# A gated graph network on one core: transfers of 125 partitions cut into 112 and 13

## The chip, the core and the metric

The kernel runs on one core of a Trainium2 chip. The metric is the device time of one execution in microseconds (us). Before the change it is 4722.07 us, the median of three runs (4720.04 to 4724.56).

A core has five instruction streams that matter here: TensorE (PE, with its weight loads PEld), VectorE (DVE), ScalarE (ACT), GpSimd (POOL) and SyncE (SP). SP only issues transfers. ACT and POOL issue transfers too. All transfers are carried by the core's 16 DMA engines. The streams wait for each other through semaphores; a finished transfer adds 16 to its semaphore.

## What is computed

12500 nodes with 128 features each, 400000 edges sorted by their destination node. Everything is float32.

```python
h = jnp.maximum(_layernorm(x, axis=-1), 0.0)
h = h @ lin_w.T + lin_b
for i in range(3):
    m = h @ weight[i]
    agg = jax.ops.segment_sum(m[src], dst, num_segments=n_nodes)
    h = gru_cell(agg, h, w_ih, w_hh, b_ih, b_hh)
return x + h
```

The GRU cell makes six products of 128 by 128 for a node, two sigmoids, a tanh and a blend with the old h. Destinations are drawn so that low node numbers get the most edges.

## The kernel before

**Tables.** Each node's h lies in DRAM twice: as `state` (features on partitions, float32) and as a row of `table` (three bfloat16 parts of 128 whose sum is the float32 value, 768 bytes). Table rows, rows of x and rows of out are written and read in chunks that put 125 nodes on 125 partitions, several nodes to a partition: 4 nodes a partition in a chunk of 500 (`chunk_rows`, L359), 2 in a unit of 250 (`unit_rows_of`, L364).

**Setup (0 to 234 us).** SP loads dst and src as 125 rows of 3200 integers (L542, L543), then weights and biases (L544 to L551), pads (L554, L558), and stores the first destination of each tile of 128 edges (L560, L561). ACT packs src and dst into one word (L1042, L1044). SP stores that packed list eight times, each shifted by 16 edges, into `edge_rows` (L566, eight stores of 1.6 million bytes). Behind these, in program order on SP, come `tnext` (L568), the bases and lows (L572, L573) and their loads back (L575, L576). DVE and POOL meanwhile look up where each strip of four nodes begins: DVE compares, POOL gathers tile minima (L722, 19 indirect transfers), DVE compares, POOL gathers tiles (L727, 19), DVE waits for `tnext` (L1366) and for the tiles (L1372), compares again (L1373 to L1391), and POOL gathers edge words from `edge_rows` (L736, 36), for which it also waits for all stores of `edge_rows` (L729). DVE then makes keys (L1433 to L1440), PE transposes them, ACT copies them, and SP stores them as `lists_dram` (L589).

**Norm and first linear layer (234 to 389 us).** 25 chunks of 500 nodes: x in by POOL (L716), DVE and ACT norm, PE transposes and multiplies. SP stores each chunk's state (L584) and its table rows (L586).

**Layer 0 (399 to 2361 us).** SP waits for all table rows (L654), loads the whole table into SBUF in seven pieces (L603), and then runs `fused_window` 50 times: each call loads the keys of a window of 128 destinations (L628, L631), stores the finished counts of the window before (L608) and its sums (L613). DVE turns keys into one-hot matrices (L1590), PE multiplies them into counts (L892), ACT copies the counts out (L1130), and PE multiplies counts by table (L872) one window later. Edges of the far nodes go through groups: POOL gathers table rows (L751), PE multiplies by one-hots (L860), DVE adds (L1537). Then `all_units` runs the GRU on 50 units of 250 nodes. On ACT a unit's order is: sigmoids (L1157), the store of table rows of the unit before last (L1192, `store_unit`), the first bfloat16 part (L1177), the store of state (L1178), tanh (L1164), the second part (L1185), the next load of state (L1145). Units are 20 unrolled and 30 in a hardware loop.

**Layers 1 and 2 (2361 to 4726 us).** The counts are loaded back window by window (L648, seven pieces) and multiplied by the table (L916), beside the gathered groups. The GRU units (L935 to L948 on PE) are threaded between these, except the last three of a layer. In layer 1 they store table rows (L1192) and state, in layer 2 they load rows of x (L1152) and store rows of out (L1194).

Of the kernel before, what the change touches and what calls it, by code (L numbers as in the profile page):

```python
# [29 lines left out]
def build(nc, x, src, dst, lin_wT, lin_b, weightT, w_ihT, w_hhT, b_ih, b_hh, out, NODES, EDGES, LAYERS):  # L30
# [9 lines left out]
    P = 128  # L40
# [6 lines left out]
    QR = 125  # L47
    TQ = TILES // QR
    GQ = TQ // TG
    WIN = 128  # L50
# [100 lines left out]
    with ctx:  # L151
# [385 lines left out]
        with nc.Block() as block:  # L537
# [3 lines left out]
            def _(sp):  # L541
                sp.dma_start(dst_rows, dst.rearrange("(q n) -> q n", q=QR)).then_inc(s_dst, 16)  # L542
                sp.dma_start(src_rows, src.rearrange("(q n) -> q n", q=QR)).then_inc(s_src, 16)  # L543
# [19 lines left out]
                sp.wait_ge(s_packed, 2)  # L563
                for i in range(SHIFTS):
                    at = i * REGION * P + (P - i * GRAIN)
                    sp.dma_start(edges[at:at + EDGES].rearrange("(q n) -> q n", q=QR), packed).then_inc(s_rows, 16)  # L566
# [6 lines left out]
                sp.dma_start(lows_dram, lo[:, :]).then_inc(s_lo_st, 16)  # L573
                sp.wait_ge(s_lo_st, 32)
# [40 lines left out]
                def fused_window(ws, w, r0, i):  # L615
# [4 lines left out]
                    for h in range(2):  # L620
# [30 lines left out]
                for stage in range(1, LAYERS + 1):  # L651
                    if stage == 1:
                        for k in range(SLOTS):
                            sp.wait_ge(s_rS[k], 16 * CITER)  # L654
                    else:
                        for k in range(2):
                            sp.wait_ge(s_urS[k], 16 * (UNITS // 2) * (stage - 1))
# [21 lines left out]
            def _(pool):  # L679
# [49 lines left out]
                pool.wait_ge(s_rows, 16 * 2 * SHIFTS)  # L729
# [25 lines left out]
                for layer in range(LAYERS):  # L755
                    if layer == 0:
                        for k in range(SLOTS):
                            pool.wait_ge(s_rS[k], 16 * CITER)
                    else:
                        for k in range(2):  # L760
                            pool.wait_ge(s_urS[k], 16 * (UNITS // 2) * layer)
# [277 lines left out]
            def _(act):  # L1039
                words = packed.bitcast(i16).rearrange("q (n c) -> q n c", c=2)  # L1040
                act.wait_ge(s_dst, 16)
                nc.scalar.copy(words[:, :, 1], dst_rows).then_inc(s_packed, 1)  # L1042
                act.wait_ge(s_src, 16)
# [24 lines left out]
                def rows_hi(it, k, u, stage):  # L1068

                    act.wait_ge(s_rT, u + 1)  # L1070
                    wait_past(act, s_rS[k], (it + stage * CITER) * 16)
# [98 lines left out]
                def unit_hi(layer, u, d, c):  # L1170
# [5 lines left out]
                    wait_past(act, s_urS[c % 2], d * 80 + 16 * (c // 2 + layer * (UNITS // 2)))  # L1176
# [10 lines left out]
                def store_unit(layer, u, d, c):  # L1187
# [109 lines left out]
                for k in range(2):  # L1297
                    act.wait_ge(s_urS[k], 16 * (UNITS // 2) * LAYERS)
# [5 lines left out]
            def _(dve):  # L1304
# [10 lines left out]
                dve.wait_ge(s_dst, 16)  # L1315
# [32 lines left out]
                dve.wait_ge(s_src, 16)  # L1348
# [325 lines left out]
                def unit_rest_of(layer, d, c):  # L1674

                    v = d * BODY + (c + layer * UNITS)
                    if layer == LAYERS - 1:
# [3 lines left out]
                        dve.wait_ge(s_urS[k], d * 80 + 16 * (c // 2 + layer * (UNITS // 2)))  # L1681
# [143 lines left out]
```

## Time and profile before

| | us |
|---|---|
| median of three runs | 4722.07 |
| the profiled execution | 4727.89 |
| its span, first to last instruction | 4726.2 |
| PE busy | 4150.7 |
| POOL busy | 2931.5 |
| DVE busy | 2276.1 |
| ACT busy | 1106.4 |

The rest of this document reads one profiled execution. The span is its time from the first to the last instruction, and 1.7 us lie around it. The page of the profile gives busy time per engine, a strip of 40 slices, the DMA queues, the chain of work that ended last (followed back from the last instruction), the costliest groups of instructions, and the kinds of transfers. The trace behind it answers narrower questions: the timeline of one engine, who waited for whom, the chain in a stretch, and busy shares in windows. A DMA share is the mean busy share of the 16 DMA engines. In the chain, "issue" is time in which the engine waited for nothing that the profile shows, and a name with q (SPq, ACTq) is the engine's queue of issuing instructions.

### The profile page before, as it was taken

How to read it: one execution, taken by the hardware profiler on the slowest of the kernel's cores; microseconds unless marked ns; L12 is line 12 of the kernel's file. 1: busy time of each engine (PE TensorE's matmuls, PEld its weight loads, DVE VectorE, ACT ScalarE, POOL GpSimd, SP SyncE). 2: the span in 40 equal slices, each digit the busy share in tenths (PEclk: the TensorE clock that was granted, in tenths of full speed). 3: DMA queues.
4: the chain of work that ended last, by engine and by line, in shares of the span. 5: the costliest groups of instructions: out<-in, count | busy, mean ns of one | idle time of the engine just before them, and what ended most of it. 6: DMA issues, size and time to landing. Idle time of an engine off the chain costs nothing.

```text
span 4726.2 us, 86815 instructions
## 1 busy us (share of the span) xinstructions
PE 4150.7 (88%) x29913; PEld 2791.5 (59%) x29913; DVE 2276.1 (48%) x4771; ACT 1106.4 (23%) x2235; POOL 2931.5 (62%) x2905
## 2 busy tenths in 40 slices
PE   2163789988899999998879999999987999999998
PEld 1131345555566666666656666666664676667666
DVE  2365999887777566565812322222231222222223
ACT  4141123333344444444500111111110000000001
POOL 3301776888866555550077777777756777777776
PEclk9956999999999999999989999999998999999999
DMA  3154233444454455454498878787859888778785
GB/s 138 60 155 134 70 103 117 141 142 142 147 174 167 171 180 188 174 177 144 133 297 245 245 237 243 236 242 230 246 170 292 243 245 237 235 236 240 226 243 170
DMA packets 389352, 899.74 MB, mean 190 GB/s; under 512 B 93465, under 2 KB 242586, under 8 KB 381094
## 3 DMA queue, kind: packets, MB, share of 16 engines
q1 hardware_dynamic: 193032, 555.11, 34.3%
q0 software_dynamic: 133968, 275.85, 21.8%
q10 hardware_dynamic: 62000, 64.02, 4.8%
q8 instruction: 230, 3.77, 0.3%
q14 instruction: 122, 1.00, 0.1%
HBM read 660.96 MB, written 233.75 MB: 189 GB/s over the span
## 4 chain that ended last, share of the span: by engine, by line
PE 69%; DVE 12%; issue 5%; DMA 4%; SPq 4%; POOL 3%; ACT 2%; ACTq 1%; DVEq 1%; POOLq 0%
PE pair L916 32%; PE ps_misc L872 15%; PE sums L860 8%; PE pair L892 7%; DVE oh_s L1590 5%; POOL rows_s L751 2%; DVE ol_s L1590 2%; PE pair L935 2%; PE pair L936 2%; SPq L648 1%; SPq L566 1%; DMA rows_s<-table,idx 1%; DMA onehot_s<-mins_dram 1%; SPq L603 1%; PE pair L939 1%
## 5 line engine op out<-in xcount | busy, mean ns | idle before, releaser
L751 POOL DMA_INDIRECT rows_s<-table,idx x2700 | 2837.8, 1051 | 1513.7 <-issue 803.9
L916 PE MATMUL pair<-parts_s,win_s 128*128 128x384 bf16 x9800 | 1693.8, 330 | 28.0 <-DMA win_s<-counts 28.0
L916 PEld LDWEIGHTS pair<-parts_s,win_s 128*128 128x128 bf16 x9800 | 961.2, 99 | 637.6 <-DMA win_s<-counts 30.6
L892 PE MATMUL pair<-oh_s,ol_s 128*128 128x392 bf16 (+1 forms) x4286 | 711.5, 300 | 163.3 <-DVE oh_s L1590 147.4
L1590 DVE TENSOR_TENSOR oh_s<-iota_w,keys 128x1568 bf16<-128x1568 f16 (+2 forms) x751 | 818.0, 1089 | 0.0
L1537 DVE TENSOR_TENSOR aggT<-aggT,sums 128x128 f32 x540 | 154.1, 285 | 1073.7 <-PE sums L860 1031.7
L860 PE MATMUL sums<-onehot_s,rows_s 128*128 128x128 bf16 x8100 | 550.9, 221 | 112.5 <-DMA rows_s<-table,idx 79.5
L892 PEld LDWEIGHTS pair<-oh_s,ol_s 128*128 128x128 bf16 x4286 | 376.4, 98 | 401.7 <-DVE oh_s L1590 171.3
L860 PEld LDWEIGHTS sums<-onehot_s,rows_s 128*128 128x128 bf16 x8100 | 504.5, 99 | 182.8 <-issue 94.1
L1590 DVE TENSOR_TENSOR ol_s<-iota_w,keys 128x512 bf16<-128x512 f16 (+3 forms) x751 | 402.3, 536 | 316.1 <-PE pair L892 311.9
L1130 ACT CAST win_s<-pair 128x784 bf16<-128x784 f32 x400 | 313.4, 814 | 622.7 <-PE pair L892 622.7
L872 PE MATMUL ps_misc<-parts_s,win_s 128*128 128x384 bf16 x2450 | 449.9, 326 | 0.0
L872 PE MATMUL ps_misc<-parts_s,aggT 128*128 128x384 bf16 x2450 | 444.0, 327 | 0.5 <-DVE dout L1548 0.5
L1130 ACT CAST aggT<-pair 128x784 bf16<-128x784 f32 x400 | 315.2, 814 | 493.1 <-PE pair L892 492.9
L1157 ACT ACTIVATE oh_s<-pair,brz 128x250 f32<-128x250 f32 x300 | 124.2, 465 | 1167.8 <-PE pair L936 1166.8
L872 PEld LDWEIGHTS ps_misc<-parts_s,aggT 128*128 128x128 bf16 x2450 | 239.5, 98 | 152.2 <-issue 3.7
L872 PEld LDWEIGHTS ps_misc<-parts_s,win_s 128*128 128x128 bf16 x2450 | 238.9, 98 | 150.8 <-issue 1.2
L1523 DVE TENSOR_TENSOR onehot_s<-iota_b,relT 128x640 bf16<-128x640 bf16 x540 | 263.6, 489 | 16.9 <-DVE raw L1682 15.6
L1114 ACT CAST idx<-src_near 128x5 int32 (+1 forms) x540 | 96.5, 196 | 442.4 <-DVE raw L1682 230.0
L935 PE MATMUL pair<-aggT,comb 128*128 (+1 forms) x600 | 185.4, 391 | 14.8 <-DMA aggT<-dense_dram 12.1
L1654 DVE SCALAR_TENSOR_TENSOR ol_s<-pair,bhh,oh_s 128x250 f32<-128x250 f32 x150 | 71.3, 476 | 244.0 <-ACT oh_s L1157 216.5
L936 PE MATMUL pair<-oh_s,whh_sb 128*128 128x250 f32 x600 | 178.1, 379 | 0.0
(175 smaller groups left out, 2111.4 us busy)
## 6 DMA issues: line engine op xcount, KB each, us to landing
win_s<-counts SPq DMA_DIRECT2D x700, 448.0 KB, 5.0
counts<-win_s SPq DMA_DIRECT2D x25, 3136.0 KB
counts<-aggT SPq DMA_DIRECT2D x25, 3136.0 KB
rows_s<-table,idx POOLq DMA_INDIRECT x2700
parts_s<-table SPq DMA_DIRECT2D x21, 1344.0 KB, 14.3
oh_s<-state ACTq DMA_DIRECT2D x150, 125.0 KB, 2.5
table<-raw ACTq DMA_DIRECT2D x100, 187.5 KB
edge_rows<-win_s SPq DMA_DIRECT2D x8, 1562.5 KB
```

Source lines behind the costliest of these rows:

```text
L751: pool.indirect_dma_start(rows[:, k, j, :], None, table, bass.IndirectOffsetOnAxis(ap=idx[:, k, j:j + 1], axis=0)).then_inc(s_got[k], 16)
L860: t = nc.tensor.matmul(sums[BANK[k]][:, 0:WIN], rows[:, k, j, part * P:(part + 1) * P], onehot[:, k, j * P:(j + 1) * P], start=(j == 0 and ...
L872: t = nc.tensor.matmul(ps_misc[:, 0:PARTS * P], windows[o][:, b, :], parts[:, b, :], start=(b == 0), stop=(b == BLOCKS - 1))
L892: t = nc.tensor.matmul(pair[m % 2][:, j * 512 + at:j * 512 + at + n], ol_s[:, buf, q, :], oh_s[:, buf, q * n:(q + 1) * n], start=first, st ...
L916: t = nc.tensor.matmul(bank[:, 0:PARTS * P], window[:, b, :], parts[:, b, :], start=(b == 0), stop=(b == BLOCKS - 1))
L935: nc.tensor.matmul(to, comb[:, layer, g * P:(g + 1) * P], a, start=True, stop=False)
L936: t = nc.tensor.matmul(to, whh_sb[:, g * P:(g + 1) * P], h, start=False, stop=True)
L1130: nc.scalar.copy(windows[o][:, :, m * 2 * SUB:(m + 1) * 2 * SUB].rearrange("p b (u d) -> p b u d", u=2), pair[m % 2][:, :].rearrange("p (u ...
L1157: t = nc.scalar.activation(unit_rz[:, c % 2, g, :], ps_rz[:, g * 256:g * 256 + UN], ACT.Sigmoid, bias=brz[:, g:g + 1])
L1523: nc.vector.tensor_tensor(onehot[:, k, :].rearrange("p (t h c) -> p t h c", t=TG, c=2), iota_b[:, :].rearrange("p (h c) -> p h c", c=2).un ...
L1537: nc.vector.tensor_tensor(at, at, sums[BANK[k]][:, 0:WIN], ALU.add).then_inc(s_taken, 1)
L1590: return nc.vector.tensor_tensor(to.rearrange("p t (h c) -> p t h c", c=2), iota.rearrange("p (h c) -> p h c", c=2).unsqueeze(1).broadcast ...
```

## The change

Every direct transfer of 125 partitions in the list below is issued as two: partitions 0 to 111 (`QCUT = 112`) and partitions 112 to 124.

- the loads of dst and src (L542, L543)
- the eight stores of `edge_rows` (L566)
- the 25 stores of table rows in the norm stage (L586)
- the 100 stores of table rows in layers 0 and 1 (L1192) and the 50 stores of out (L1194)

Waits on their semaphores count 32 for a pair where they counted 16. Loads of x are left as they are.

Two steps of SP are also moved. In the setup, `tnext`, the bases and the lows now come before the stores of `edge_rows`. At the start of layer 0, the loads of the keys of windows 0 and 1 (`load_keys`, cut out of `fused_window`) now come before the seven loads of the table.

```diff
+    QCUT = QR // 16 * 16
-                sp.dma_start(dst_rows, dst.rearrange("(q n) -> q n", q=QR)).then_inc(s_dst, 16)
-                sp.dma_start(src_rows, src.rearrange("(q n) -> q n", q=QR)).then_inc(s_src, 16)
+                for to, rows_of, loaded in ((dst_rows, dst, s_dst), (src_rows, src, s_src)):
+                    for a, z in ((0, QCUT), (QCUT, QR)):
+                        sp.dma_start(to[a:z, :], rows_of.rearrange("(q n) -> q n", q=QR)[a:z, :]).then_inc(loaded, 16)
...
+                sp.wait_ge(s_min_st, 32)
+                sp.dma_start(tnext, mins_dram.rearrange("a b -> (a b)")[1:TILES + 1].rearrange(
+                    "(q g) -> q g", g=TQ)).then_inc(s_next, 16)
+
+                sp.wait_ge(s_lo, 1)
+                sp.dma_start(bases_dram, lo_i[:, :]).then_inc(s_lo_st, 16)
+                sp.dma_start(lows_dram, lo[:, :]).then_inc(s_lo_st, 16)
                 sp.wait_ge(s_packed, 2)
                 for i in range(SHIFTS):
                     at = i * REGION * P + (P - i * GRAIN)
-                    sp.dma_start(edges[at:at + EDGES].rearrange("(q n) -> q n", q=QR), packed).then_inc(s_rows, 16)
-                sp.wait_ge(s_min_st, 32)
-                sp.dma_start(tnext, mins_dram.rearrange("a b -> (a b)")[1:TILES + 1].rearrange(
-                    "(q g) -> q g", g=TQ)).then_inc(s_next, 16)
-
-                sp.wait_ge(s_lo, 1)
-                sp.dma_start(bases_dram, lo_i[:, :]).then_inc(s_lo_st, 16)
-                sp.dma_start(lows_dram, lo[:, :]).then_inc(s_lo_st, 16)
+                    for a, z in ((0, QCUT), (QCUT, QR)):
+                        sp.dma_start(edges[at:at + EDGES].rearrange("(q n) -> q n", q=QR)[a:z, :],
+                                     packed[a:z, :]).then_inc(s_rows, 16)
...
-                            sp.dma_start(chunk_rows(table, c), hrow[:, k, :]).then_inc(s_rS[k], 16)
+                            for a, z in ((0, QCUT), (QCUT, CP)):
+                                sp.dma_start(chunk_rows(table, c)[a:z, :], hrow[a:z, k, :]).then_inc(s_rS[k], 16)
...
+                def fused_window(ws, w, r0, i):
+
+                    if ws >= 2:
+                        load_keys(ws, w, i)
                     if ws >= 1:
-                        store_counts(1 - o, w - 1)
+                        store_counts(1 - ws % 2, w - 1)
...
                         if stage == 1:
+                            sp.wait_ge(s_lists, 16)
+                            load_keys(0, 0, 0)
+                            load_keys(1, 1, 0)
                             for h in range(PIECES):
                                 load_parts(h, 0)
-                            sp.wait_ge(s_lists, 16)
                             build_loops(sp, fused_window)
...
                     if layer < LAYERS - 1:
-                        act.dma_start(unit_rows_of(tables[(layer + 1) % 2], u), unit_rows[:, k, :]).then_inc(s_urS[k], 16)
+                        for a, z in ((0, QCUT), (QCUT, CP)):
+                            act.dma_start(unit_rows_of(tables[(layer + 1) % 2], u)[a:z, :], unit_rows[a:z, k, :]).then_inc(
+                                s_urS[k], 16)
                     else:
-                        act.dma_start(unit_rows_of(out, u), unit_out[:, k, 0:UJ * P]).then_inc(s_urS[k], 16)
+                        for a, z in ((0, QCUT), (QCUT, CP)):
+                            act.dma_start(unit_rows_of(out, u)[a:z, :], unit_out[a:z, k, 0:UJ * P]).then_inc(s_urS[k], 16)
```

## Rows read from the trace of the kernel before

**Rows 1.** Page, parts 1 (busy time) and 4 (chain by engine)

```profile
PE 4150.7 (88%) x29913; PEld 2791.5 (59%) x29913; DVE 2276.1 (48%) x4771; ACT 1106.4 (23%) x2235; POOL 2931.5 (62%) x2905
...
PE 69%; DVE 12%; issue 5%; DMA 4%; SPq 4%; POOL 3%; ACT 2%; ACTq 1%; DVEq 1%; POOLq 0%
```

**Rows 2.** Chain of waits, first 400 us: start, us, what

```profile
1.35 27.78 DMA aggT<-in_src
...
51.01 12.39 SPq L566
...
87.56 49.01 DMA onehot_s<-mins_dram
...
389.46 9.04 DMA table<-parts_s
```

**Rows 3.** Windows: stretch, us, busy by engine, PEclk, DMA share, GB/s

```profile
100.00:133.00 33.00, 0.00 (x0) 0.00 (x0) 0.00 (x0) 0.00 (x0) 0.00 (x0) 1.00 0.31 133
...
399.00:427.00 28.00, 0.00 (x0) 0.00 (x0) 5.88 (x2) 0.00 (x0) 14.29 (x15) 0.50 1.05 309
```

**Rows 4.** Timeline, setup: start, us, engine, line, operation, tiles, count

```profile
13.21 10.86 SPq L550 DMA_DIRECT2D bih<-in_b_ih  x1
...
17.30 3.75 ACT L1042 CAST win_s<-aggT 125x3200 int16<-125x3200 int32 x1 [15.12 <-DMA aggT<-in_dst]
...
26.42 0.18 DVE L1337 CAST parts_s<-parts_s 128x19 int32<-128x19 f32 x1
...
27.83 3.50 SPq L558 DMA_DIRECT2D edge_rows<-onehot_s  x8
...
31.71 0.30 SPq L561 DMA_DIRECT2D mins_dram<-oh_s  x1
...
34.45 1.36 POOL L722 DMA_INDIRECT rows_s<-mins_dram,parts_s  x1 [27.04 <-DMA mins_dram<-oh_s]
...
69.52 0.94 POOL L727 DMA_INDIRECT win_s<-in_dst,parts_s  x1 [8.88 <-DVE parts_s L1363]
...
91.98 0.94 POOL L727 DMA_INDIRECT win_s<-in_dst,parts_s  x1 [0.30 <-issue]
...
137.31 1.42 DVE L1373 CAST rows_s<-win_s 128x2432 f32<-128x2432 int32 x1
...
147.65 0.94 POOL L736 DMA_INDIRECT aggT<-edge_rows,parts_s  x1 [54.72 <-DVE parts_s L1391]
```

**Rows 5.** Page, part 6: DMA issues, KB each, us to landing

```profile
lists_dram<-parts_s SPq DMA_DIRECT2D x1, 2304.0 KB, 7.0
...
state<-oh_s ACTq DMA_DIRECT2D x100, 125.0 KB, 3.4
```

**Rows 6.** Timeline, SP and DVE, last table store to first window

```profile
398.78 27.87 SPq L603 DMA_DIRECT2D parts_s<-table  x7
...
405.80 0.49 DVE L1523 TENSOR_TENSOR onehot_s<-iota_b,relT 128x640 bf16<-128x640 bf16 x1
...
426.69 4.50 SPq L628 DMA_DIRECT2D raw<-lists_dram  x1
...
433.30 0.44 SPq L628 DMA_DIRECT2D raw<-lists_dram  x1
...
437.08 1.16 DVE L1584 COPY keys<-raw 128x448 f16<-128x448 f16 x4 [30.79 <-DMA raw<-lists_dram]
```

**Rows 7.** Chain, gate units of layer 0, loop part

```profile
2232.29 0.29 ACTq L1192
...
2235.55 0.29 ACTq L1192
```

**Rows 8.** Waits, gate units of layer 0: us in total, times, longest

```profile
ACT raw L1177 <- DMA table<-raw: 19.1, 21, 1.8
```

**Rows 9.** Chain by line, 2600 to 3500 us (layer 1)

```profile
by line: PE pair L916 66.9%; PE sums L860 12.5%; PE pair L935 3.8%; PE pair L936 3.6%; POOL rows_s L751 3.2%; issue 3.2%; PE pair L940 1.8%; PE pair L939 1.8%; PE ps_misc L948 1.2%; PE pair L924 0.9%; DMA rows_s<-table,idx 0.7%; ACT oh_s L1
```

**Rows 10.** Waits, 2440 to 3520 us (layer 1)

```profile
POOL rows_s L751 <- ACT idx L1114: 29.4, 37, 6.1
```

More of the change, by code:

```diff
@@ L561, in _ @@
                 sp.dma_start(mins_dram[QR:QR + 1, :], big[:, :]).then_inc(s_min_st, 16)
-                sp.wait_ge(s_packed, 2)
-                for i in range(SHIFTS):
-                    at = i * REGION * P + (P - i * GRAIN)
-                    sp.dma_start(edges[at:at + EDGES].rearrange("(q n) -> q n", q=QR), packed).then_inc(s_rows, 16)
                 sp.wait_ge(s_min_st, 32)
@@ L573, in _ @@
                 sp.dma_start(lows_dram, lo[:, :]).then_inc(s_lo_st, 16)
+                sp.wait_ge(s_packed, 2)
+                for i in range(SHIFTS):
+                    at = i * REGION * P + (P - i * GRAIN)
+                    for a, z in ((0, QCUT), (QCUT, QR)):
+                        sp.dma_start(edges[at:at + EDGES].rearrange("(q n) -> q n", q=QR)[a:z, :],
+                                     packed[a:z, :]).then_inc(s_rows, 16)
                 sp.wait_ge(s_lo_st, 32)
@@ L653, in _ @@
                         for k in range(SLOTS):
-                            sp.wait_ge(s_rS[k], 16 * CITER)
+                            sp.wait_ge(s_rS[k], 32 * CITER)
                     else:
                         for k in range(2):
-                            sp.wait_ge(s_urS[k], 16 * (UNITS // 2) * (stage - 1))
+                            sp.wait_ge(s_urS[k], 32 * (UNITS // 2) * (stage - 1))
                     with sp.If(wide):
@@ L757, in _ @@
                         for k in range(SLOTS):
-                            pool.wait_ge(s_rS[k], 16 * CITER)
+                            pool.wait_ge(s_rS[k], 32 * CITER)
                     else:
                         for k in range(2):
-                            pool.wait_ge(s_urS[k], 16 * (UNITS // 2) * layer)
+                            pool.wait_ge(s_urS[k], 32 * (UNITS // 2) * layer)
                     with pool.If(wide):
@@ L1040, in _ @@
                 words = packed.bitcast(i16).rearrange("q (n c) -> q n c", c=2)
-                act.wait_ge(s_dst, 16)
+                act.wait_ge(s_dst, 32)
                 nc.scalar.copy(words[:, :, 1], dst_rows).then_inc(s_packed, 1)
-                act.wait_ge(s_src, 16)
+                act.wait_ge(s_src, 32)
                 nc.scalar.copy(words[:, :, 0], src_rows).then_inc(s_packed, 1)
@@ L1070, in rows_hi @@
                     act.wait_ge(s_rT, u + 1)
-                    wait_past(act, s_rS[k], (it + stage * CITER) * 16)
+                    wait_past(act, s_rS[k], (it + stage * CITER) * 32)
                     nc.scalar.copy(part_of(k, 0), ps_rows[0:CP, :].rearrange("p (j n) -> p j n", j=CJ)).then_inc(s_hi, 1)
@@ L1175, in unit_hi @@
                     act.wait_ge(s_urT, d * BODY + (c + layer * UNITS + 1))
-                    wait_past(act, s_urS[c % 2], d * 80 + 16 * (c // 2 + layer * (UNITS // 2)))
+                    wait_past(act, s_urS[c % 2], d * 160 + 32 * (c // 2 + layer * (UNITS // 2)))
                     nc.scalar.copy(unit_part(c, 0), ps_unit[0:CP, 0:UJ * P].rearrange("p (j n) -> p j n", j=UJ)).then_inc(s_uhi, 1)
@@ L1314, in _ @@
                 dve.sem_inc(s_xused, SLOTS)
[L1315 removed]
+                dve.wait_ge(s_dst, 32)
                 nc.vector.tensor_copy(dst_f, dst_rows).then_inc(s_dstf, 1)
@@ L1347, in _ @@
                                         ALU.subtract).then_inc(s_rel, 1)
-                dve.wait_ge(s_src, 16)
+                dve.wait_ge(s_src, 32)
                 dve.wait_ge(s_packed, 2)
@@ L1680, in unit_rest_of @@
                         dve.wait_ge(s_ux[c % 2], d * 80 + 16 * (c // 2 + 1))
-                        dve.wait_ge(s_urS[k], d * 80 + 16 * (c // 2 + layer * (UNITS // 2)))
+                        dve.wait_ge(s_urS[k], d * 160 + 32 * (c // 2 + layer * (UNITS // 2)))
                         nc.vector.tensor_tensor(unit_out[:, k, 0:UJ * P], ps_unit[0:CP, 0:UJ * P], unit_x[:, c % 2, :],
```

6 lines of the change are left out of this document (3 added, 3 removed).

## The prediction

> **What bounds the kernel now.** I read the page first. PE is busy 88% of the span and carries 69% of the chain; SP's queue and DMA carry 4% each [rows 1]. An average like that hides a setup in which PE does next to nothing, so the next view is the chain of the first 400 us. There the long pieces are transfers: src lands after 27.78 us, SP sits in issue after issue of L566 for 12.39 us and the like, `tnext` takes 49.01 us, and the last table store of the norm stage takes 9.04 us [rows 2]. The third view asks what these transfers cost the DMA engines. From 100 to 133 us only stores of `edge_rows` move, and the DMA share is 0.31 at 133 GB/s [rows 3]. That is 5 of 16 engines (0.3125), each at 26.6 GB/s. From 399 to 427 us the table is loaded on 128 partitions, and the share is 1.05 at 309 GB/s [rows 3]. So a transfer of 125 partitions works 5 engines with 25 rows each, one of 128 works all of them. Last I read the timeline around each wait, and the chain in the GRU units and in layer 1.
>
> A page's rule fits this: the Trainium skill, "DMA: Bandwidth & Descriptors", section "Why a DMA increments its semaphore by 16 and not by 1", takes the largest number up to 16 that divides the partition count. That gives 5 for 125, 16 for 112 and 13 for 13, and the trace agrees on the 5. Another line of that page speaks against the change, and is weighed among the rivals.
>
> **The loads of dst and src.** dst lands 16.4 us after its issue at 0.89 [rows 4], src 12 us after dst [rows 2, 4]. 25 rows of 12.8 kB at 26.6 GB/s are 12.0 us, so 4.4 us are fixed. Cut in two, an engine gets 7 rows and at most one more: 8 rows are 3.8 us, if 112 and 13 spread over all engines. No row shows a 112 or a 13; the bound above is that the 13 rows stay on one engine, 20 rows, 9.6 us. I take 3.8 because 128 spreads. dst then lands at 9.1 and src at 12.9. ACT packs dst in 3.75 us and src in as much [rows 4], done at 16.7.
>
> **The start of POOL's gathers.** L722 starts at 34.45, 2.4 us after SP issued the minima [rows 4]. SP was late: it sat 10.86 us in L550, behind the large loads, and the pads took 3.50 us more [rows 4]. With 3.2 million bytes gone by 13 us I let SP reach the minima at 20.6 instead of 32.0, and the gathers start at 23.0, 11.5 us early. DVE's index for them, ready at 26.6 [rows 4], moves with dst to 18.5, and bounds the gain at 15.5. If SP stays slow the gain is 0.
>
> **The rest of setup.** From L722 to L727 are 35.1 us, the 19 issues of L727 take 23.4 us (69.52 to 92.92) [rows 4], so they end at 81.5. Today the tiles are there long before `tnext` lands at 136.6 [rows 2], because SP issues `tnext` only behind eight stores. Moved ahead of them it lands near 26. It costs the stores a wait of 2.4 us for the minima and three issues; they are then issued at 24. The stores: eight times 8 rows are 31 us, at 337 GB/s (the store of 2304 KB on 128 partitions in 7.0 us [rows 5]) 38 us, at twice that 76 us. The last two end at 62 and 100. What is late next is the last tile gather: 3.5 us of landing (estimate, the L736 gathers behave so) gives 85.0. From L1373 to L736 are 10.3 us [rows 4]. L736 starts at 95.3 instead of 147.65: **52.3 us saved**. The stores would decide only beyond 71 us, that is below 180 GB/s. Ends: 40 if SP stays slow, 58 if the index bounds and one stall of 2 us goes too. From L736 to the last table store, 242 us, DVE, PE and ACT pass work to each other; SP's 25 extra issues lie in its waits, cost nothing there, and would cost 0.3 us a chunk without that cover.
>
> **The start of layer 0.** The last table store lands after 9.04 us [rows 2]. 25 rows become 8; a store of 125 KB on 128 partitions lands in 3.4 us [rows 5], so 4 us, between 3.4 and 9. SP then issued seven table loads for 27.87 us, and only then the keys, where L628 sat 4.50 us more; the first keys came to DVE at 437.08 [rows 6]. With keys first SP needs about 0.4 and 1.9 us for each of two pairs, and from 433.30 to 437.08 are 3.8 us for the second: 6.1 us in all, keys at 400. With the 4.50 us stall they come at 404. DVE is done with its own start at 406.3 [rows 6], after 11 us of idle that the profile gives no reason for. I take 404: **33 us saved**, 29 to 37. The table loads are not gone: their 28 us now lie beside window 0, where DVE and PE need only keys, and PE needs the table a window later. Without that cover all 28 us would return. Late next is DVE, which is the chain through window 0.
>
> **The GRU units of layer 0.** Here the change costs. The chain of a unit in the loop goes through ACT's queue: L1192 (0.29 us), L1178, tanh, four steps of DVE, and again L1192 3.26 us later [rows 7]. A second issue stands ahead of L1177, L1178 and the tanh, and DVE waits for that tanh. It costs 0.29 us and 0.04 between issues, and in the loop up to 0.13 more for its address. 50 units at 0.33 are 16.5 us. Ends: 10 if only the 30 loop units pay, 20 at 0.40. Faster landing gives little back: ACT waited for table stores 21 times, 19.1 us in all [rows 8], but mostly beside the wait for PE; 0.5 us. **16 us lost.**
>
> **Layers 1 and 2.** L916 and L860 make 79% of the chain, POOL's gathers 3% [rows 9]. The 100 extra issues on ACT lie beside PE's matmuls and cost nothing. Without that cover they would delay the indices that POOL waits for: 37 waits, 29.4 us [rows 10]; 9 longer by 0.33 are 3 us. Lighter load on five DMA engines may give up to 8 back. I take 0. In the last units of each layer PE has ended, and two more issues of 0.33 each stand in the chain: **1 us lost**.
>
> **The sum.** 52.3 + 33 - 16 - 1 = 68.3. The span of 4726.2 becomes 4657.9, the profiled execution of 4727.89 becomes 4659.6. That execution is 5.8 us above the median of 4722.07, so the forecast for the median is 4654. Its ends: 58 + 37 - 10 + 8 = 93 saved and 40 + 29 - 20 - 4 = 45, both unlikely at once; 85 to 50 is 4637 to 4672.
>
> **Rivals.** First, the 13 rows run on one engine. Then each store of `edge_rows` is 20 rows, 9.6 us, eight are 77 us, and with the later dst they end near 110. L736 follows them: 38 us saved instead of 52. With 31 at the start of layer 0 and 17 lost it is 4670. For it: no row shows a transfer of few large rows. Against it: 25 of 125 rows on an engine is an even cut.
>
> Second, cutting does not spread anything: the parts follow each other at the rate of one transfer. Then only the two moved steps gain. The stores start at 33 as now and end near 131, so the setup gives 17 us, the start of layer 0 gives 28, and the units lose 16: 4693. For it speaks no row; against it the 0.31 beside 1.05 [rows 3]. The Trainium skill, "DMA: Bandwidth & Descriptors", section "Rules for kernel authors", says of two transfers to disjoint partition halves "Don't bother": both halves already spray over all 16 engines. Its halves are whole ones; the share of 0.31 says that 125 partitions do not spray.
>
> Third, slower than before: ACT's queue becomes what layers 1 and 2 wait for. There are 150 extra issues on ACT. At 0.33 us each, all on the path, they cost 50 us, still under the 85 saved. The point of decision is 0.57 us on the path for each; at 0.9 they would cost 135 and the kernel would take 4772. For it speaks that issues do wait when the DMA engines are behind, as SP's did in L550 and L566 [rows 2, 4], and that POOL already waits for ACT's indices [rows 10], against it that POOL holds three groups of indices ahead and PE carries the chain [rows 9].
>
> **Chances.** The forecast's case has 0.75, one engine for 13 rows 0.1, no spreading 0.08, slower 0.03, and 0.04 are left for gains that shrink for a reason I don't see (two thirds of that still faster). The range of 8 in 10 takes the main case and the first rival: 4634 to 4680. About 0.2% (9 us) is what a measurement of this kernel can tell from no change: faster 0.95, same 0.02, slower 0.03.
>
> **What would show it.** Setup: stores of `edge_rows` over by 65 us with a DMA share near 0.9, SP's minima near 20, L736 at 95. The first keys on DVE about 17 us after the last table store rather than 48. Units of layer 0: a period of 3.6 us in the loop rather than 3.26, and two L1192 in the chain. Layer 1 as long as before. Wrong would be: a DMA share of 0.3 in the stores, L736 right behind the last store, or POOL waits on L1114 that grow.

## The result, and the profile after

The changed kernel takes 4670.6 us (median of 4 runs, 4667.4 to 4673.4) where the kernel before, run beside it, takes 4723.3 (4 runs, 4720.0 to 4724.7). The ratio is 0.9889, interval 0.9872 to 0.9906: 1.1% faster. The forecast was 4654. The profiled execution took 4672.9 us, its span is 4671.2, so between the two profiles 55.0 us went where 68.3 were forecast.

Line numbers of the changed file are higher: by 2 to 5 in most of SP's part (10 at the stores of `edge_rows`, L576), and by 12 to 15 elsewhere. POOL's three sets of gathers are L734, L739 and L748 (L722, L727, L736 before), the unit store is L1205 (L1192), the keys' copy L1599 (L1584). They are called the first, second and third set of gathers below.

The page, parts 1 and 4, answering to [rows 1]. SP's and DMA's parts of the chain fall from 4% each to 2%, and PE's share grows only because the span is shorter:

```profile
PE 4152.5 (89%) x29913; PEld 2791.6 (60%) x29913; DVE 2278.3 (49%) x4771; ACT 1106.0 (24%) x2235; POOL 2941.1 (63%) x2905
...
PE 70%; DVE 13%; issue 6%; POOL 3%; ACT 3%; SPq 2%; DMA 2%; ACTq 1%; DVEq 1%; POOLq 0%
```

To see where the 55 us are, the span is cut at four instructions that both traces have: the issue of the last table store of the norm stage, the first copy of keys on DVE, the load of the dense sums ahead of layer 0's GRU units, and the first table load of layers 1 and 2. Starts in us, from the timelines:

| | before | after | difference of the stage | forecast |
|---|---|---|---|---|
| last table store issued | 389.5 | 344.8 | -44.6 | -52.3 |
| first keys on DVE | 437.1 | 356.1 | -36.4 | -33 |
| dense sums loaded | 2178.7 | 2097.4 | -0.3 | 0 |
| layer 1 begins | 2360.8 | 2305.2 | +25.7 | +16 |
| layer 2 begins | 3545.3 | 3488.8 | -0.9 | 0 |
| end | 4726.2 | 4671.2 | +1.5 | +1 |

Setup first. The windows view of the stretch in which the stores of `edge_rows` run (stretch, us, busy by engine, PEclk, DMA share, GB/s), against the share of 0.31 in [rows 3]:

```profile
30.00:58.00 28.00, 21.41 (x54) 9.47 (x53) 3.39 (x3) 23.44 (x54) 16.38 (x18) 1.00 0.99 301
```

All 16 engines are full. The eight stores carry 12.8 MB, which at 301 GB/s is 43 us (an estimate from this row), so that they end near 66 rather than at 130. The timeline of setup, answering to [rows 4] (start, us, engine, line, operation; in brackets the idle time before it and its releaser):

```profile
10.85 1.83 DVE L1331 CAST aggT<-aggT 125x3200 f32<-125x3200 int32 x1 [10.70 <-DMA aggT<-in_dst]
...
20.61 0.30 SPq L563 DMA_DIRECT2D mins_dram<-oh_s  x1
...
23.02 35.66 SPq L576 DMA_DIRECT2D edge_rows<-win_s  x16
...
22.89 2.95 POOL L734 DMA_INDIRECT rows_s<-mins_dram,parts_s  x1 [15.47 <-DMA mins_dram<-oh_s]
...
50.62 0.94 POOL L734 DMA_INDIRECT rows_s<-mins_dram,parts_s  x1 [0.30 <-issue]
...
65.69 0.65 DVE L1374 TENSOR_TENSOR rows_s<-rows_s,parts_s 128x475 f32<-128x475 f32 x1 [32.23 <-DMA rows_s<-mins_dram,parts_s]
...
68.51 0.94 POOL L739 DMA_INDIRECT win_s<-in_dst,parts_s  x1 [16.95 <-DVE parts_s L1378]
...
93.40 1.43 DVE L1388 CAST rows_s<-win_s 128x2432 f32<-128x2432 int32 x1 [25.04 <-DMA win_s<-in_dst,parts_s]
...
103.75 0.94 POOL L748 DMA_INDIRECT aggT<-edge_rows,parts_s  x1 [11.84 <-DVE parts_s L1406]
```

SP reaches the minima at 20.6 and POOL starts at 22.9, both as forecast. L748 is released by DVE, not by a store. But its start is 103.75 and not 95.3, and the rows say where most of these 8.5 us went: the last of the 19 gathers L734 is issued at 50.62, and DVE has them at 65.69. They needed 15.1 us to land. Before, the last was issued at 59.70 and DVE went on at 66.71, 7.0 us.

The start of layer 0, SP and DVE, answering to [rows 6]:

```profile
344.83 0.82 SPq L591 DMA_DIRECT2D table<-parts_s  x2
348.87 0.42 SPq L633 DMA_DIRECT2D raw<-lists_dram  x1
...
352.15 7.71 SPq L608 DMA_DIRECT2D parts_s<-table  x3
...
350.26 5.39 DVE L1746 MEMSET aggT<- 128x6400 f32 x1 [5.59 <-issue]
355.69 0.49 DVE L1538 TENSOR_TENSOR onehot_s<-iota_b,relT 128x640 bf16<-128x640 bf16 x1
356.09 1.35 DVE L1599 COPY keys<-raw 128x448 f16<-128x448 f16 x4
```

The store lands in 4.0 us, the keys are asked for at 348.9, ahead of the table loads, and the copy of keys has no wait for them: it follows DVE's own start. From the last table store to the first keys are 11.3 us, 47.6 before.

The chain in the gate units of layer 0, answering to [rows 7], with a whole unit between two pairs of stores:

```profile
2164.11 0.34 ACTq L1205
2164.47 0.04 ACTq L1205
2164.57 0.03 issue
2164.60 0.34 ACTq L1205
...
2165.11 0.36 ACTq L1190
2165.47 0.05 issue
2165.51 0.51 ACT ol_s L1176
2166.05 0.43 DVE oh_s L1679
...
2167.30 0.43 DVE raw L1712
...
2167.87 0.34 ACTq L1205
```

Two L1205 stand in the chain ahead of L1190 and the tanh, and the unit takes 3.76 us (3.86 for its neighbour), not 3.26. From the start of the first issue to the start of the second are 0.49 us: 0.34 of issue and 0.15 of small steps between them, taken here as the register work for the address: in the unrolled units, whose addresses are constants, they are 0.02 to 0.04. The first issue itself costs 0.34, 0.29 before [rows 7].

Waits of layer 1 (2440 to 3470 us), answering to [rows 10]:

```profile
POOL rows_s L763 <- ACT idx L1126: 21.8, 34, 4.1
```

POOL waits less for ACT's indices than before (29.4 us, 37 times), not more.

### The profile page after: what moved, and what is told of

It reads as the page before. It is cut to its first block, busy times and chain, and to the rows that moved or that the text cites. A ratio compares the mean times of both kernels' runs of the same rounds, so it can differ in the third digit from the quotient of the medians.

```text
span 4671.2 us, 87270 instructions
## 1 busy us (share of the span) xinstructions
PE 4152.5 (89%) x29913; PEld 2791.6 (60%) x29913; DVE 2278.3 (49%) x4771; ACT 1106.0 (24%) x2235; POOL 2941.1 (63%) x2905
## 3 DMA queue, kind: packets, MB, share of 16 engines
q1 hardware_dynamic: 193872, 555.11, 35.1%
## 4 chain that ended last, share of the span: by engine, by line
PE 70%; DVE 13%; issue 6%; POOL 3%; ACT 3%; SPq 2%; DMA 2%; ACTq 1%; DVEq 1%; POOLq 0%
PE pair L928 32%; PE ps_misc L884 15%; PE sums L872 8%; PE pair L904 8%; DVE oh_s L1605 6%; DVE ol_s L1605 2%; PE pair L947 2%; POOL rows_s L763 2%; PE pair L948 2%; SPq L658 1%; ACTq L1205 1%; PE pair L951 1%; PE pair L952 1%; POOL aggT L748 1%; DMA win_s<-counts 1%
## 5 line engine op out<-in xcount | busy, mean ns | idle before, releaser
L947 PE MATMUL pair<-aggT,comb 128*128 (+1 forms) x600 | 185.5, 391 | 15.1 <-DMA aggT<-dense_dram 12.4
```

Of the source, the lines that this page charges most:

```text
L947: nc.tensor.matmul(to, comb[:, layer, g * P:(g + 1) * P], a, start=True, stop=False)
```

## The experiments

Each kernel ran on one chip with the kernel before beside it, and its ratio is to that. A kernel with one run is read by its trace rather than by its time. Diffs are against the changed kernel unless said otherwise; numbers of the waits that follow the count of transfers are left out.

### The unit stores whole again

```diff
                     if layer < LAYERS - 1:
-                        for a, z in ((0, QCUT), (QCUT, CP)):
-                            act.dma_start(unit_rows_of(tables[(layer + 1) % 2], u)[a:z, :], unit_rows[a:z, k, :]).then_inc(
-                                s_urS[k], 16)
+                        act.dma_start(unit_rows_of(tables[(layer + 1) % 2], u), unit_rows[:, k, :]).then_inc(s_urS[k], 16)
```

The stores of the output likewise.

> The changed kernel, with the 150 stores of the GRU units (table rows in layers 0 and 1, rows of out in layer 2) whole again, 125 partitions each; all else as changed. Theory: the second issue on ACT costs 0.58 us a unit in the loop of layer 0 (period 3.84 against 3.26) and 0.47 in the unrolled units. The period then returns to 3.26, the stretch from the load of the dense sums to the first table load of layer 1 shrinks from 207.8 us to about 182, and the time falls by 25 us against the changed kernel, to about 4645; layers 1 and 2 stay as long as they are. Rival: the longer units come from the earlier start or from crowded DMA engines, not from the issues; then the period stays near 3.8 and the time near 4670.

Measured: 4641.0 us (4 runs, 4638.9 to 4646.1), ratio 0.9826 [0.9810, 0.9843] to before; the intervals of this and of the changed kernel do not touch. The stretch from the dense sums to layer 1 falls from 207.8 to 181.5 us, 182.1 before. Its chain in the loop:

```profile
2142.17 0.29 ACTq L1204
...
2145.48 0.29 ACTq L1204
```

The period is back to 3.3 us and the issue to 0.29. The cut of the unit stores costs 26 us by the stretch. (The medians lie 29.6 us apart; the rest is outside it, above all in the setup, where this execution's third set of gathers starts 4.8 us earlier.) What it buys is the end of ACT's waits for the landing of a store (18.0 us in 22 waits here, 19.1 in 21 in [rows 8], none in the changed kernel), but these lay mostly beside other waits, and the stretch grew all the same.

### The 13 rows first

```diff
-                        for a, z in ((0, QCUT), (QCUT, CP)):
+                        for a, z in ((QCUT, CP), (0, QCUT)):
```

in both stores of a unit.

> The changed kernel with the two parts of each GRU unit's store in the other order: 13 partitions first, then 112. In the changed kernel the first issue (112) takes 0.32 us and the second (13) takes 0.42. Theory A: an issue of 13 partitions is dearer in itself; then the first takes 0.42 and the second 0.32. Theory B: an issue that directly follows another is dearer; then the first takes 0.32 and the second 0.42 again. The time is the same in either case, about 4671.

Measured: 4667.2 us (one run), stretch 207.4 us against 207.8. The unrolled units of the changed kernel (first fence, 112 then 13) and of this one (second, 13 then 112):

```profile
2296.53 0.32 ACTq L1205
2296.88 0.42 ACTq L1205
```

```profile
2289.23 0.32 ACTq L1205
2289.59 0.36 ACTq L1205
```

Neither theory holds cleanly. Whichever part is second costs more than the first, and the 13 rows 0.06 us more in that place. The order of the parts is worth nothing that can be measured; the count of issues is what costs.

### The stores of edge_rows in two halves

```diff
                 for i in range(SHIFTS):
+                    if i == SHIFTS // 2:
+                        sp.wait_ge(s_rowgot, 16 * SC)
                     at = i * REGION * P + (P - i * GRAIN)
```

> The changed kernel, with SP waiting, after four of the eight shifted stores of the packed list, until the first 19 gathers (tile minima) have landed. Theory: the 15 us that the last of these gathers took to land (50.6 to 65.6 us) are the queue of the stores on all 16 DMA engines. With half the stores done by about 42 us they land near 54, the second set of gathers starts near 57 and not 68.5, and the gathers of edge words (the third set) near 95 and not 103.75: 8.5 us saved. The second half of the stores is done near 74, beside the second set. Rival: the gathers are slow to land by themselves (descriptors made by POOL), then they land near 65 as before and nothing is saved, or the stores end later and hold the third set.

Measured: 4666.0 us (one run), L748's instruction starts at 96.7 instead of 103.8. DVE and the DMA share:

```profile
53.83 0.65 DVE L1376 TENSOR_TENSOR rows_s<-rows_s,parts_s 128x475 f32<-128x475 f32 x1 [20.43 <-DMA rows_s<-mins_dram,parts_s]
...
86.32 1.43 DVE L1390 CAST rows_s<-win_s 128x2432 f32<-128x2432 int32 x1 [29.81 <-DMA win_s<-in_dst,parts_s]
```

```profile
57.00:75.00 18.00, 8.49 (x17) 3.53 (x16) 0.00 (x0) 9.06 (x15) 13.73 (x15) 0.90 1.01 292
```

With the first half of the stores out of the way when the last gathers are issued (50.55), these land in 3.3 us rather than 15: full DMA engines had held them up. Then the second half of the stores fills the engines from 57 on, and the second set of gathers, whose last is issued at 79.11, lands after 7.2 us instead of 2.4. So 4.8 us are given back in the second set. The four other kernels whose setup is cut like the changed one's (the unit stores whole, the 13 rows first, the keys late, the norm stores whole) start the third set between 99.0 and 100.9; the changed kernel's own profile, at 103.8, is later than all of them, for no reason that the profile shows. Beside these four the halves are worth 2 to 4 us, beside that profile 7. By the clock the gain can't be told from noise: 4666.0 is one run, and the changed kernel's four go from 4667.4 to 4673.4.

### The keys behind the table loads again

```diff
                         if stage == 1:
+                            for h in range(PIECES):
+                                load_parts(h, 0)
                             sp.wait_ge(s_lists, 16)
                             load_keys(0, 0, 0)
                             load_keys(1, 1, 0)
-                            for h in range(PIECES):
-                                load_parts(h, 0)
```

> The changed kernel with the keys of windows 0 and 1 loaded behind the seven table loads again, as before the change. Theory: the first keys wait for 28 us of table loads, so the first copy of keys on DVE comes 39 us after the issue of the last table store of the norm stage and not 11.3 us; the time rises by 28 us to about 4699. Rival: DVE's start (its clearing of the sums, done 10.9 us after that store) or later work hides part of it; then it rises by less than 20.

Measured: 4697.1 us (one run). The timeline, SP and DVE:

```profile
346.25 27.55 SPq L608 DMA_DIRECT2D parts_s<-table  x7
373.85 4.50 SPq L633 DMA_DIRECT2D raw<-lists_dram  x1
...
384.54 1.16 DVE L1599 COPY keys<-raw 128x448 f16<-128x448 f16 x4 [30.97 <-DMA raw<-lists_dram]
```

From the last table store (341.60) to the first keys are 42.9 us, 11.3 with the move. In this stage the move of the key loads ahead of the seven table loads is worth 31.7 us, more than half of what the whole change brings, and not one partition is cut for it. The whole time rises by less, 26.5 us beside the median of the changed kernel and 24.2 beside its profiled span: this execution's last table store was issued 3.2 us earlier, and its last layer took 3.1 us less. That is below the 28 of the theory and above the 20 of the rival. The stall of 4.50 us in the first issue behind the table loads is there to the hundredth.

### The stores of edge_rows whole

```diff
-                    for a, z in ((0, QCUT), (QCUT, QR)):
-                        sp.dma_start(edges[at:at + EDGES].rearrange("(q n) -> q n", q=QR)[a:z, :],
-                                     packed[a:z, :]).then_inc(s_rows, 16)
+                    sp.dma_start(edges[at:at + EDGES].rearrange("(q n) -> q n", q=QR), packed).then_inc(s_rows, 16)
```

> The changed kernel with the eight stores of the packed list whole again (125 partitions each), still behind the load of the next tile's minima. Theory: whole stores run on 5 of the 16 DMA engines and take 12.2 us each, so they move from 23 to about 123 us at a DMA share near 0.31. The gathers of tile minima are no worse off than with all engines busy, but the gathers of edge words wait for the last store: they start near 125 us and not 99 to 104, and the time rises by 21 to 26 us, to about 4693. Rival: the moved load alone was worth the gain, the split of these stores nothing; then they start near 104 at the latest and the time stays near 4670.

Measured: 4696.8 us (one run). The third set of gathers waits for the stores:

```profile
127.57 1.09 POOL L746 DMA_INDIRECT aggT<-edge_rows,parts_s  x1 [44.22 <-DMA edge_rows<-win_s]
```

The cut of these eight stores is worth 24 us beside the changed kernel's profile and 27 to 29 beside the four others; the time rises by 26 us. While they ran on five engines, the first set of gathers came to DVE at 57.1, and at 60.9 to 65.7 while they ran on sixteen; its last issue is near 50.4 in all.

### The same stores cut after 96 rows

```diff
-                    for a, z in ((0, QCUT), (QCUT, QR)):
+                    for a, z in ((0, 96), (96, QR)):
```

Both parts are there and the bytes are the same; the second has 29 rows.

> The changed kernel with the eight stores of the packed list cut at 96 and not at 112: 96 and 29 partitions. Theory by the divisor: 96 rows spread over 16 engines, 6 each, but 29 has no divisor up to 16 other than 1, so 29 rows follow each other on one engine. That engine has 35 rows a store, 16.8 us at 26.6 GB/s, 134 us for eight; the gathers of edge words start near 160 us, 60 us later than in the changed kernel, and the time is near 4728. Rival: rows spread evenly whatever their number; then 29 rows make 2 an engine, 8 rows in all as with 112 and 13, and the time is that of the changed kernel, near 4670.

Measured: 4741.5 us (one run), 20 us more than the kernel before.

```profile
171.56 0.94 POOL L748 DMA_INDIRECT aggT<-edge_rows,parts_s  x1 [87.15 <-DMA edge_rows<-win_s]
```

```profile
60.00:140.00 80.00, 10.87 (x32) 5.73 (x32) 15.68 (x55) 6.19 (x10) 17.92 (x19) 0.59 0.30 99
145.00:165.00 20.00, 0.00 (x0) 0.00 (x0) 0.00 (x0) 0.00 (x0) 0.00 (x0) 0.50 0.06 27
```

The second row settles it. SP has issued everything by 139 us and no other engine works, yet the stores run on until 170 us, at a DMA share of 0.06 and 27 GB/s. One engine of 16 is a share of 0.0625, and 26.6 GB/s was one engine's rate in the forecast. That engine carries the 29 rows and 6 of the 96: 35 rows of 12.8 kB, eight times, 3.58 MB, which from 23 to 170 us is 24 GB/s. So it is not the cut that spreads the rows, but the counts on its two sides. The Trainium skill, "DMA: Bandwidth & Descriptors", section "Why a DMA increments its semaphore by 16 and not by 1", takes the largest divisor up to 16, which is 1 for 29. The trace agrees. The advice of the same page against two transfers to disjoint partition halves ("Rules for kernel authors") gives as its reason that both halves use all 16 engines anyway. For these 125 partitions that reason is missing, and the cut into 112 and 13 pays: a share of 0.99 and not 0.31.

### The norm stage's table stores whole

```diff
-                            for a, z in ((0, QCUT), (QCUT, CP)):
-                                sp.dma_start(chunk_rows(table, c)[a:z, :], hrow[a:z, k, :]).then_inc(s_rS[k], 16)
+                            sp.dma_start(chunk_rows(table, c), hrow[:, k, :]).then_inc(s_rS[k], 16)
```

> The changed kernel with the 25 stores of table rows in the norm stage whole again. Theory: the last of these stores lands after 9 us and not 4.0, and SP's first key load, POOL's gathers and DVE's start all wait for it; the first copy of keys comes near 16 us after that store is issued, not 11.3 to 11.8, and the time rises by 5 us. The norm stage itself keeps its 6.1 us a chunk either way. Rival: DVE's idle time ahead of its clearing of the sums (11 us before the change, 5.6 after) has nothing to do with these stores; then the keys still come at 11.5 to 12 us.

Measured: 4675.7 us (one run).

```profile
342.15 0.29 SPq L590 DMA_DIRECT2D table<-parts_s  x1
349.80 0.41 SPq L632 DMA_DIRECT2D raw<-lists_dram  x1
```

```profile
351.02 5.39 DVE L1745 MEMSET aggT<- 128x6400 f32 x1 [9.03 <-issue]
```

From the third gathers to the last table store are 241.2 us, with the stores cut 241.1: the 25 extra issues cost nothing there, as forecast. At the end SP's first key load, which waits for the whole store, comes 7.65 us after its issue and not 4.04, 3.6 us later, and the keys come 14.7 us after that issue instead of 11.3. DVE's idle time ahead of its memset, to which the profile gives no releaser, grows with the landing (11 us before, 9.0 here, 5.6 in the changed kernel and 5.5 to 6.3 in all others with this store cut). Why it does is open.

### tnext behind the stores again

SP's wait for the minima, the load of `tnext` and the two stores that follow it stand behind the loop over `SHIFTS` again, where they stood before.

> The changed kernel with the load of the next tile's minima, the bases and the lows issued behind the eight cut stores again, as before the change. Theory: once the stores are done near 62 us, that load lands near 65, still ahead of the tiles that DVE needs at 88 to 93, so the gathers of edge words start at 99 to 104 as in the changed kernel, and the time stays near 4668: this move is worth nothing beside the cut. Rival: DVE waits for it ahead of the tiles, and the three transfers behind the stores crowd the gathers; then the gathers of edge words start 5 us or more later.

Measured: 4670.4 us (one run). `tnext` comes at 72.6 and the tiles after it:

```profile
72.57 0.19 DVE L1382 TENSOR_TENSOR onehot_s<-oh_s,onehot_s 125x25 f32<-125x25 f32 x1 [9.23 <-DMA onehot_s<-mins_dram]
...
89.17 1.43 DVE L1388 CAST rows_s<-win_s 128x2432 f32<-128x2432 int32 x1 [15.80 <-DMA win_s<-in_dst,parts_s]
```

Once the stores are cut, moving `tnext` ahead of them is worth nothing: 16.6 us remain until the tiles land.

### The unit stores cut alone

The same edit of L1192's store and of the output's, made on the kernel before, and nothing else of the change.

> The kernel before with one part of the change alone: the 150 stores of the GRU units cut into 112 and 13, all else as before. Theory: the stretch from the load of the dense sums to layer 1 grows from 182.1 to 208 us, layers 1 and 2 keep their length, and the time is 26 us above before: slower by 0.55%, near 4748. Rival: in the changed kernel the longer units were due to something else; then the time stays within 0.2% of before.

Measured: 4751.2 us (4 runs, 4748.4 to 4755.5) against 4720.7, ratio 1.0063 [1.0046, 1.0080]: 0.6% slower. The stretch grows from 182.1 to 209.6 us, layer 1 by 4 us, the last layer shrinks by 2.5. This part of the change is a loss with or without the others.

### The stores of layer 0's units issued by SP, whole

SP does nothing in the stretch of the units. All 150 stores of the units are whole again, and in layer 0 they move from ACT's queue to SP's. A third edit is in the setup. There SP waits for the first set of gathers after the fifth store of `edge_rows`, not after the fourth as in the halves above.

```diff
                 for i in range(SHIFTS):
+                    if i == 5:
+                        sp.wait_ge(s_rowgot, 16 * SC)
...
+                def store_units(d, last):
+
+                    for i in range(BODY):
+                        u, e, c = unit_in_order(d, i)
+                        sp.wait_ge(s_urC, e * BODY + (c + 1))
+                        sp.dma_start(unit_rows_of(tables[1], u), unit_rows[:, c % 2, :]).then_inc(s_urS[c % 2], 16)
...
                             sp.dma_start(aggT[:, 0:ND], dense_dram).then_inc(s_aggL, 16)
+                            units_in_order(sp, store_units)
...
-                            if begun >= 2:
+                            if begun >= 2 and stores:
                                 store_unit(layer, *before(i, 2))
...
-                            all_units(layer)
+                            all_units(layer, False)
```

> The changed kernel with three edits: all 150 stores of the GRU units are whole again; in layer 0 they are issued by SP, which has nothing else to do there, and not by ACT; and SP waits after five of the eight stores of the packed list until the first 19 gathers have landed. Theory: without any store issue on ACT the period of a unit in the loop of layer 0 falls to what DVE and the tanh need, 3.07 us as in the unrolled units before the change, so the stretch from the load of the dense sums to layer 1 is 182 - 6 = about 176 us; the setup gains 3 us. The time is near 4632, 8 us under that with whole stores on ACT (4641). Rival: the store is then bound by SP's wait or by landing on 5 engines, and the stretch stays at 182 or grows.

Measured: 4637.4 us (4 runs, 4633.6 to 4642.8), ratio 0.9815 [0.9799, 0.9832]. The stretch takes 181.6 us, no less than with ACT's whole stores (181.5). The chain:

```profile
2218.78 3.45 DMA table<-raw
...
2228.21 3.37 DMA table<-raw
```

With the issue gone from ACT's queue, the next bound is the landing of the store, which frees the buffer that ACT writes: the rival. ACT waits for it 32 times, 28.1 us in all. The time is 3.6 us below that with whole stores on ACT (4641.0), and it can't come from the stretch; the third set of gathers starts at 94.8 here and at 99.0 there.

### The same, cut into 112 and 13

```diff
+                        for a, z in ((0, QCUT), (QCUT, CP)):
+                            sp.dma_start(unit_rows_of(tables[1], u)[a:z, :], unit_rows[a:z, c % 2, :]).then_inc(s_urS[c % 2], 16)
```

in place of the whole store in `store_units`; the stores that ACT still issues stay cut.

> The changed kernel with every store cut as there, but the cut stores of layer 0's GRU units issued by SP instead of ACT, and with the wait of SP after five of the eight stores of the packed list. With whole stores on SP (units_by_sp) ACT waited 28.1 us for their landing, which took 3.4 us, and the stretch from the load of the dense sums to layer 1 stayed at 181.6 us. Theory: cut stores land about 1.5 us sooner, so these waits go, and with no issue on ACT the period is 3.07 us or a little more everywhere: the stretch is 173 to 176 us, the time about 4632. In layers 1 and 2 the cut stores stay on ACT and cost nothing beside PE, as in the changed kernel. Rival: SP's own way from DVE's last step to the landing (its wait, two issues of 0.8 us in all) takes what the cut gains; then it stays at 181 and the time at 4640.

Measured: 4627.9 us (4 runs, 4625.2 to 4636.4), ratio 0.9805 [0.9789, 0.9821]. It is the fastest of all, 0.85% below the changed kernel by the two ratios. Two edits share this: the issuing queue, read in the stretch of the units, and SP's wait in the setup. The stretch takes 176.1 us, at the upper end of the theory, and the third set of gathers starts at 95.3: with five stores ahead and three behind, the first set lands in 6.6 us and the second in 2.4. Chain and waits of the units:

```profile
2220.94 0.51 ACT ol_s L1187
2221.47 0.43 DVE oh_s L1692
...
2224.01 0.51 ACT ol_s L1187
```

```profile
ACT raw L1200 <- DMA table<-raw: 1.9, 3, 0.7
```

The period is 3.07 us and no issue stands in it: DVE's steps and the tanh are all. Here the cut pays, because an idle queue bears its issues and the landing was what the unit waited for.

## Why the prediction was right or wrong

**What bounds, and the spreading.** Right. The share went from 0.31 to 0.99, the stores were over near 66 (forecast 62), and the cut after 96 rows, where the stores ended at a share of 0.06, shows the count of engines as the cause. The second rival (no spreading) is out.

**The first rival gave 4670, and the median is 4671, but its mechanism isn't what happened.** With 13 rows on one engine the third gathers would follow the stores at 110; they follow DVE at 103.8. The run with 29 rows on one engine shows what the rival would look like: a share that falls to 0.06 and a third set of gathers that waits for a store. The rival's time came about because two terms missed by 8 and 10 us; a time that fits proves no cause.

**The loads of dst and src.** Half right: dst landed at 10.85, between the forecast 9.1 and 17.2 before, src at 18.4 rather than 12.9. It mattered little; the gathers' start was set by the minima, and the stores were issued at 23.0 (forecast 24).

**The start of POOL's gathers.** Right: minima at 20.6, start at 22.9 (forecast 20.6 and 23.0). That it came right to a tenth is luck. The bytes of dst and src were not gone by 13 us (src landed at 18.4), and the pads took longer than before (7.6 us for L556 and L560, 4.9 for L554 and L558 before); the two bias loads took 7.0 us instead of 13.1.

**The rest of setup.** Here a step failed. The prediction took the 35.1 us from the first to the second set of gathers over unchanged, and in them the landing of 7.0 us. But the same change fills the engines with stores just then, and the gathers landed 15.1 us after the last issue (10.6 to 12.2 in the other kernels with the stores cut). That is 8.1 us in this execution, and 3.6 to 5.2 in the four others. The 19 issues took 27.7 us from first to last instead of 25.3, 2.5 more. Together 10.6, of which 2.0 came back, since the second set landed 1.5 us after the end of its last issue and not 3.5. So L748 started at 103.8, at 99 to 101 in the other kernels, rather than at 95.3. Halving the stores and leaving them whole both move this landing (3.3 and 6.7 us), so its cause is shown.

The 2.5 us are not the stores' doing: with whole stores the 19 issues take 27.4 us as well. They lie in the first two issues of the set, 2.95 and 4.19 us where they took 1.36 and 3.30. The second ends 0.8 us after a 3.49 us pass of DVE (L1368, L1353 before) in these two traces and in that with whole stores, so POOL may have waited for DVE there; this wasn't tried.

The prediction counted when the stores end but not whom they hold up while they run. What followed it, 242 us, was right (241.1). The prediction moved `tnext` so that it would not be late, and gave this no price of its own; beside the cut it was worth nothing.

**The start of layer 0.** Right in place, 3 us better than forecast: 36.4 instead of 33. The two steps add up: the cut stores alone shorten the stage from 47.6 to 42.9 us (the run with the keys late), the move from there to 11.3. What bound in the end was another thing than forecast. The prediction put the keys at 404 by a stall of 4.50 us in the first key load; there was none (0.42). It left DVE's own start at 406.3; that start is what the first keys followed, and it came 5.5 us sooner after the issue of the last table store, all of it by DVE's shorter idle time (5.6 us, 11.1 before). The 28 us of table loads did stay beside window 0: the build of layer 0 took 1741.3 us, 1741.6 before.

**The GRU units of layer 0.** The mechanism was right, the term was too small: 25.7 us instead of 16, beyond its end of 20. The second issue was priced at 0.33 us in the chain. In the loop the second issue costs 0.34, its address 0.15 and the first issue 0.05 more, together about 0.55 by the periods (3.81 on average against 3.26); in the unrolled units 0.47 (3.54 against 3.07). 30 times 0.55 and 20 times 0.47 are 26 us. The prediction named 0.13 for the address and didn't put it into its value. It also took the price of an issue over from the one of 125 rows that it had, 0.29; the first of the two, 112 rows, took 0.32 to 0.34, and the 13 rows behind it 0.42 in the unrolled units. Whether the count of engines makes an issue dearer wasn't tried.

**Layers 1 and 2.** Right: -0.9 and +1.5 us, both within what these layers differ by from one kernel's trace to the next (3 to 5 us), and POOL's waits for indices shrank. The third rival is out as well: the price of an issue did come to 0.55 us, near its 0.57, but only for the 50 units of layer 0, since in layer 1 PE hides it.

**The sum.** Forecast 68.3, measured 55.0. Setup missed by 7.7 and the units by 9.7, the start of layer 0 gave back 3.4 and the rest 0.7: 13.3 too much. In the setup a price was read in a trace in which the stores kept five engines busy, and used in a kernel in which the change had filled all sixteen. In the units the price of another transfer was taken, and a cost that the text itself named was left out of the value.

## What to carry to other kernels

Look at the partition count of a large transfer: where a window of nothing else shows a DMA share like 0.31, cut it so that both parts have counts that spread (112 and 13 of 125, not 96 and 29). Cut only what someone waits for, and count each extra issue at its full price (0.5 us here) wherever its queue is in the chain; if another queue is idle, give it the stores, and then the cut pays too. When a transfer is made to fill all engines, ask which small gathers run beside it, for they pay.

## What the runs showed of the hardware

- The issue of a unit's store on ACT has a price that depends on its shape and place: 0.29 us for 125 rows; 0.32 to 0.34 for 112 or 13 rows when they come first; directly behind another, in the unrolled units, 0.36 for 112 and 0.42 to 0.45 for 13. In the loop the second took 0.34 and started 0.15 us later.
- 29 rows of 12.8 kB ran on one engine (a DMA share of 0.06 at 27 GB/s where nothing else moved). The cut with them made eight stores take some 147 us, against 100 whole [rows 2, 3] and about 43 in 112 and 13.
- The first set of indirect gathers landed 7 us after its last issue beside stores on five engines, 11 to 15 us beside stores on all sixteen (15 in the changed kernel's trace, 11 to 12 in five others), and 3.3 where the stores had paused.
- The idle time of DVE before its first step of layer 0 followed the landing of the last table store (11, 9.0, 5.6 us of idle for landings within 9.0, 7.65 and 4.0) with no releaser in the profile. Its cause wasn't tried.
